# A four-layer model on one core: who copies the turned probability blocks of the second layer's attention

**Profiler page.** How to read it: one execution, slowest core, us unless ns; L and a number is a source line. 1 busy time by engine, 2 the same in 40 slices (tenths; PEclk the granted TensorE clock), 3 DMA queues, 4 the chain that set the end, 5 groups by cost and what they waited for, 6 DMA issues and landing times. The chain is left out here.

```text
span 2393.4 us, 51165 instructions
## 1 busy us (share of the span) xinstructions
PE 2134.4 (89%) x19252; PEld 1325.6 (55%) x19252; DVE 1706.0 (71%) x4929; ACT 1260.7 (53%) x2560; POOL 941.6 (39%) x1175
## 2 busy tenths in 40 slices
PE   5679998998999999999999697799999985899886
PEld 2447777996767777767777575233333333333333
DVE  7666664775666676677666554789999955588895
ACT  2246665565666666666666333167666673323312
POOL 2036665664667733555333122111121110054462
PEclk9689998999999999999999799599999998999998
DMA  6311113214011100000000035211111101000000
GB/s 174 115 52 35 36 33 87 56 32 145 17 36 18 35 2 19 2 19 2 2 2 2 13 102 157 59 36 36 37 39 47 41 6 37 1 0 0 9 9 18
DMA packets 77908, 93.78 MB, mean 39 GB/s; under 512 B 10145, under 2 KB 56242, under 8 KB 76002
## 3 DMA queue, kind: packets, MB, share of 16 engines
q1 hardware_dynamic: 64178, 77.23, 10.7%
q0 software_dynamic: 13488, 13.28, 2.8%
HBM read 54.55 MB, written 35.53 MB: 38 GB/s over the span
## 5 line engine op out<-in xcount | busy, mean ns | idle before, releaser
L1066 ACT ACTIVATE WA<-a_E 128x1024 f32<-128x1024 f32 (+1 forms) x320 | 282.8, 939 | 129.0 <-PE a_E L999 71.3
L979 PE MATMUL a_S<-a_KS,a_QS 54*128 54x512 bf16 (+3 forms) x768 | 202.4, 354 | 37.7 <-DVE a_mx L1101 26.3
L455 POOL TENSOR_SCALAR WA<-WA,a1b_rinv 128x1024 f32<-128x1024 f32 (+3 forms) x192 | 140.5, 747 | 238.5 <-DVE a1b_rinv L750 238.4
L570 PE MATMUL a1b_O<-a1b_PT,WA 128*64 128x128 f32 x3072 | 189.8, 277 | 0.8 <-DVE WA L743 0.8
L570 PEld LDWEIGHTS a1b_O<-a1b_PT,WA 128*64 128x64 f32 x3072 | 166.7, 137 | 40.8 <-issue 34.0
L535 PE MATMUL a1b_B<-a1b_Kf,a1b_Qf 64*128 64x512 f32 (+2 forms) x768 | 186.6, 484 | 1.3 <-DVE a1b_firstmax L737 1.1
L455 POOL TENSOR_SCALAR XR<-XR,a1b_rinv 128x768 f32<-128x768 f32 (+3 forms) x192 | 140.8, 748 | 117.5 <-DVE a1b_rinv L750 117.5
L743 DVE COPY a1b_PT<-a1b_A 128x512 f32<-128x512 f32 x96 | 66.3, 691 | 166.4 <-PE a1b_A L552 166.4
L979 PEld LDWEIGHTS a_S<-a_KS,a_QS 54*128 54x128 bf16 x768 | 53.5, 94 | 207.1 <-DVE a_mx L1101 102.0
L1017 PE MATMUL a_O<-WA,V 128*9 128x512 f32 (+3 forms) x1536 | 160.6, 506 | 0.1
L1099 DVE TENSOR_REDUCE a_mx<-a_S 128x1 f32<-128x512 f32 x256 | 156.9, 682 | 1.7 <-PE a_S L979 1.7
(11 more groups left out here) (497 smaller groups left out, 5411.1 us busy)
## 6 DMA issues: line engine op xcount, KB each, us to landing
WA<-in_w SPq DMA_DIRECT2D x8, 1024.0 KB, 9.1
a_QS<-qstack SPq DMA_DIRECT2D x32, 216.0 KB
a_KS<-kstack SPq DMA_DIRECT2D x32, 216.0 KB
a1b_tb<-tab SPq DMA_DIRECT2D x12, 512.0 KB, 4.8
qstack<-f_parts SPq DMA_DIRECT2D x24, 256.0 KB, 3.9
kstack<-f_parts SPq DMA_DIRECT2D x24, 256.0 KB, 4.1
f_slots<-f1r_zrows SPq DMA_DIRECT2D x9, 516.0 KB
f1t_xs<-f_slots SPq DMA_DIRECT2D x9, 516.0 KB, 7.2
```

What stands on the lines that cost most here:

```text
L455: pool.tensor_scalar(v, v, rinv[:, e, u, part:part + 1], 1.0, ALU.mult, ALU.mult).then_inc(n_sb, 1)
L570: ins = pe.matmul(pO[head, at:at + P], V[p % 2][:, j, head], turned(step, u, part * (TT - e) + j), start=(j == 0), stop=(j == i))
L979: ins = pe.matmul(pS[(at + half) % SB][:, lo:lo + n], QS[s][ROW[half], pair, i * P:(i + 1) * P], KS[s][ROW[half], pair, c * CH:c * CH + n] ...
L1066: act.activation(PT[q % NP][:, :, 0:w], pE[q % 2][:, :, 0:w], ACT.Exp).then_inc(e_sb, 1)
```

**Timings so far.**

| | before |
|---|---|
| time, median of 3 | 2400.52 us (2400.21 to 2401.78) |
| the profiled execution's own time / its span | 2395.25 us / 2393.4 us |
| TensorE (PE) busy, whole span | 2134.4 us (89%) |
| VectorE (DVE) busy | 1706.0 us (71%) |
| ScalarE (ACT) busy | 1260.7 us (53%) |
| GpSimd (POOL) busy | 941.6 us (39%) |
| 572 to 1338 us (the `a1b` steps): PE / DVE / ACT / POOL busy | 749.11 / 530.82 / 496.75 / 403.60 of 766.00 us |
| 145 to 398 us (the `a` steps): PE / DVE / ACT / POOL busy | 243.51 / 168.53 / 163.01 / 168.75 of 253.00 us |

**Computes.**

```python
q, k, v = jnp.einsum('bsx,xMnd->Mbnsd', x, qkv)
a = jnp.einsum('bnsd,bntd->bnst', q, k) * q.shape[-1] ** (-0.5)
cum = jnp.cumsum(rpe_bias[:, :s], axis=-1)
rel = jnp.arange(s)[:, None] - jnp.arange(s)[None, :]
bias = jnp.where(rel >= 0, cum[:, jnp.clip(rel, 0)], PAD)
a = jax.nn.softmax(a + bias, axis=-1)
mix = jnp.einsum('bnst,bntd->bnsd', a, v)
return jnp.einsum('bnsd,ndx->bsx', mix, out_w)
```

**Change tried.** Of the six copies of a step ScalarE now makes four and VectorE two: after the second round of turns ScalarE copies both banks, one after the other. The counts that the waits on `t_sb_a` and `t_sb_d` compare with are adapted; the third round waits for ScalarE alone.

```diff
--- before.py
+++ after.py
@@ -364,7 +364,7 @@
     R = C * HG
     K = P - 1
     UNIT = (TT + 1) * P
-    ROUNDS = 3
+    BY_ACT, BY_DVE = 4, 2
     TILES = ((0, 1, 6, 7), (2, 3, 4, 5))
     wq, wk, wv, wo = ph.sb("wq", [P, P]), ph.sb("wk", [P, P]), ph.sb("wv", [P, P]), ph.sb("wo", [P, P])
     tb = ph.sb("tb", [P, 2, HG, T])
@@ -526,8 +526,8 @@
                     if n == 0 and step:
                         pe.wait_ge(s_sb, step * R - 1 + u)
                     elif n == 1 and step >= 2:
-                        pe.wait_ge(t_sb_a, (step - 2) * ROUNDS + 1)
-                        pe.wait_ge(t_sb_d, (step - 2) * ROUNDS + 1)
+                        pe.wait_ge(t_sb_a, (step - 2) * BY_ACT + 1)
+                        pe.wait_ge(t_sb_d, (step - 2) * BY_DVE + 1)
                     elif n == 1 and step:
                         pe.wait_ge(s_sb, HG + u + 1)
                     elif n == 2:
@@ -540,11 +540,13 @@
                 if r == 0 and step + 1 < ALL:
                     pe.wait_ge(s_sb, (step + 1) * R + 2 * HG)
                 elif r == 0:
-                    pe.wait_ge(t_sb_a, (step - 1) * ROUNDS + 1)
-                    pe.wait_ge(t_sb_d, (step - 1) * ROUNDS + 1)
-                elif r == 2 or step:
-                    pe.wait_ge(t_sb_a, step * ROUNDS + (0, 0, 2)[r])
-                    pe.wait_ge(t_sb_d, step * ROUNDS + (0, 0, 2)[r])
+                    pe.wait_ge(t_sb_a, (step - 1) * BY_ACT + 1)
+                    pe.wait_ge(t_sb_d, (step - 1) * BY_DVE + 1)
+                elif r == 2:
+                    pe.wait_ge(t_sb_a, step * BY_ACT + 3)
+                elif step:
+                    pe.wait_ge(t_sb_a, step * BY_ACT)
+                    pe.wait_ge(t_sb_d, step * BY_DVE)
                 blocks = [(r, k) for k in range(TT)] if r < 2 else [(0, TT), (1, TT)]
                 for j, (u, k) in enumerate(blocks):
                     for h in range(2):
@@ -555,8 +557,8 @@
 
             def values(step):
                 p, e = divmod(step, E)
-                pe.wait_ge(t_sb_a, (step + 1) * ROUNDS)
-                pe.wait_ge(t_sb_d, (step + 1) * ROUNDS)
+                pe.wait_ge(t_sb_a, (step + 1) * BY_ACT)
+                pe.wait_ge(t_sb_d, (step + 1) * BY_DVE)
                 if e == 0:
                     pe.wait_ge(v_sb, p * 2 + 2)
                 if e % 2 == 0:
@@ -669,8 +671,10 @@
                                accum_out=rsum[:, e, u, part:part + 1]).then_inc(p_sb, 1)
 
             def copy(step, r):
-                act.wait_ge(t_ps, step * ROUNDS + r + 1)
+                act.wait_ge(t_ps, step * 3 + r + 1)
                 act.copy(*half(step, r, 0)).then_inc(t_sb_a, 1)
+                if r == 1:
+                    act.copy(*half(step, r, 1)).then_inc(t_sb_a, 1)
 
             def empty(p, h):
                 act.wait_ge(pv_ps, p * E + 2 * h + 2)
@@ -739,7 +743,7 @@
                                          scalar=least, op0=ALU.add, op1=ALU.min, accum_out=peak).then_inc(s_sb, 1)
 
             def copy(step, r):
-                dve.wait_ge(t_ps, step * ROUNDS + r + 1)
+                dve.wait_ge(t_ps, step * 3 + r + 1)
                 dve.tensor_copy(*half(step, r, 1)).then_inc(t_sb_d, 1)
 
             def inverse(step, u):
@@ -777,7 +781,6 @@
                     copy(step, 0)
                     for u in range(HG):
                         bias(step + 2, order[0], u)
-                    copy(step, 1)
                     bias(step + 2, order[1], 0)
                     copy(step, 2)
                     bias(step + 2, order[1], 1)
```

**Outcome.** The kernel needs nearly the same time, 0.36% less.

| | before | after |
|---|---|---|
| time, median of 15 runs | 2400.52 us (2397.23 to 2406.55) | 2393.12 us (2386.54 to 2397.99) |
| ratio | | 0.9964, 95% interval 0.9955 to 0.9973 |
| profiled execution / its span | 2395.25 / 2393.4 us | 2392.97 / 2391.1 us |
| VectorE / ScalarE busy, whole span | 1706.0 / 1260.7 us | 1636.0 / 1318.1 us |

The change made the kernel 7.4 us faster; 22 us were forecast. The copies did move: VectorE lost 70 us of work, ScalarE gained 57 us. The profile of before that stands ahead of the prediction is of an execution in which no signal of a first round of turns was late (what that means follows); the later profiles, of either kernel, have them in most steps in which GpSimd issues an indirect DMA as the round ends.

A forecast was written before the change was run, and what follows sets the result against it. TensorE was taken to bound the kernel where the change acts. A gain of 0.22 us in each of 128 steps, about 28 us, less a fifth, about 22 us, gave 2378 us, range 2367 to 2394 us.

The forecast's parts named there:

- TensorE waits in the third round of turns for VectorE's late copy, and ScalarE would be done earlier.: Second attention stretch: this wait costs 10.7 us in 48 steps; the third round may start 0.25, 0.34, 0.06 us earlier.
- The added copy on ScalarE is swallowed by its idle time, and nothing behind takes the gain back.: After the second round: ScalarE's 0.74 us idle before its last copy absorbs the added 0.58 us; VectorE reaches later work sooner.
- Sum: 0.22 us in each of 128 steps, less a fifth.: All attention steps: about 28 us, cut to about 22 us because steps with a long exponential gain almost nothing.
- The strongest way to the other side: ScalarE's second copy ends after VectorE's would have.: All steps: 896- and 1024-column exponentials make ScalarE's second copy about 0.2 us later, giving 2426 us; slower by over 0.2%: 0.06.
- The three steps from which the gain was read: Second stretch: VectorE's copy ended at 806.46, 814.63, 822.72 us; ScalarE's pair would end at 806.21, 814.29, 822.66 us.

**Why the prediction was right in its mechanism and three times too high in its size.**

The main cause of the measured outcome: the change shortens a step of the attention by 0.13 to 0.34 us, 0.26 us in the mean, but only where GpSimd is not issuing an indirect DMA when a round of turns ends. About half of the 128 steps have one, and there the change gains next to nothing. With 64 indirect gathers replaced by plain loads, the kernel before took 2395.8 us and the changed one 2370.1 us, a gain of 25.7 us; with the gathers in place the gain was 7.4 us, and 4.5 us in the runs beside these.

- *TensorE waits in the third round of turns for VectorE's late copy, and ScalarE would be done earlier.* Right where no indirect DMA is near. (It was the largest wait of TensorE's matmuls that names another engine; its weight loads, which overlap with them, waited longer, 28.4 us in all for VectorE's row maxima.) In steps of the same kind, 8.06 us became 7.72 us. Over the four kinds of step the gains were 0.22, 0.34, 0.34 and 0.13 us; 0.22 us had been forecast as their mean, and 0.26 us came. The forecast counted ScalarE's pair as two full copies of 0.58 us one behind the other; in the trace the second starts 0.47 us after the first (915.56 and 916.03 us).
- *The added copy on ScalarE is swallowed by its idle time, and nothing behind takes the gain back.* Right in those steps but one: the last 62 full steps of the second stretch, which have no indirect DMA, gained 13.6 us together, from a trace of each kernel taken on the same chip. In the odd one ScalarE has, in either kernel, two table loads of 1.28 us before its copies of the second round; with the change the third round waited 2.2 us for its second copy and began 6.46 us after the first turn in place of 5.93, the granted clock was 0.90 in place of 1.00 from 925 to 942 us, and the step took 12.42 us in place of 10.27.
- *Sum: 0.22 us in each of 128 steps, less a fifth.* This is the step that failed: the gain was counted for all 128 steps, and about 62 had it. In the 33 steps before those, 32 of which have indirect gathers, the changed kernel took 275.0 and 277.0 us in its two profiles, the kernel before 274.3 us in the profile that shows late signals: no gain, but a loss of 0.6 to 2.7 us. In the first stretch, where GpSimd scatters rows by indirect DMAs, 23 regular steps went from 185.4 to 184.5 us. The fifth taken off was for long exponentials, not for this.
- *The strongest way to the other side: ScalarE's second copy ends after VectorE's would have.* Foreseen for all steps at 0.2 us, it happened in part of them: beside an indirect DMA ScalarE's pair of copies ended 4.01 us after the first turn, where VectorE's copy had ended at 3.88 us in the kernel before. The cause was not the long exponentials that the forecast named, but the late signal.

The three steps from which the gain was read did have an indirect DMA beside their first round. This is one of them, from the profile of the kernel before that the prediction used:

```profile
802.88 0.72 PE L552 MATMUL a1b_A<-ident,WA 64*128 64x64 f32 x16
802.96 1.59 POOL L1536 DMA_INDIRECT f1acc<-f_outs,f1slot  x1 [0.16 <-issue]
...
803.64 0.58 ACT L673 COPY a1b_PT<-a1b_A 128x512 f32<-128x512 f32 x1
```

The copy starts 0.76 us after the first turn: in that execution the signal was on time in every step, with or without an indirect DMA. So the late signals could not be read from it, and what it showed of these three steps did not hold in the later executions that were profiled.

How a late signal comes about is read from one step of the changed kernel. TensorE turns the first head's blocks from 675.42 us; by the profile they end at 676.14 us. ScalarE and VectorE, both waiting for that signal alone, start at 676.79 and 676.80 us. GpSimd had begun an indirect DMA at 675.53 us. The Trainium skill ("Perfetto Trace Analysis", the section "Tensor Engine Instruction (MATMUL, LD_WEIGHTS)") says that a matmul's end in a profile is estimated, and that its semaphore update is pushed only once PSUM has acknowledged the writes. The trace agrees as far as it goes: between the end that it shows and the start of what it released lay 0.65 us here, and 0.05 us in a step without an indirect DMA.

The late first-round copies push back what is behind them, and ScalarE further than VectorE. In the kernel before, VectorE began its second-round copy 0.72 us after ScalarE in a step without an indirect DMA (912.07 and 911.35 us; 0.62 us in one of the same kind as the next, 938.49 and 937.87 us), and only 0.24 us after it in a step with one (671.27 and 671.03 us). A second copy on ScalarE starts 0.48 us after the first (678.36 and 678.84 us), so it comes before VectorE's would have in a step without an indirect DMA, and after it in a step with one.

That mainly the overlap in time does it, and not the indirect DMAs as such, was tested with all work kept: with the two DMAs of a step begun only after the first and the third round's signals, the second stretch took 749.7 us in place of 762.5, no first-round copy of ScalarE beside these DMAs came late, and the kernel took 2385.1 us beside 2404.4 us for the kernel before. The stretch stayed 9.6 us over the 740.1 us that it took without gathers; 5.1 us of that are in four steps where GpSimd, held up by the moved DMAs, came late with its copy of the next weights. The first stretch grew from 245.4 to 251.1 us: there the moved DMAs held back signals of the second round instead, and two steps waited for weights in the same way. The kernel before was not run with its DMAs moved, so the 19.4 us are not the change's worth alone.

Two things stay open. Why an indirect DMA holds TensorE's signal back was not tried. Nor was it found why the first profiled execution of the kernel before, at 2395.25 us, has the same indirect DMAs at the same places and no late signal, where a later one, at 2403.63 us, has late signals beside nearly all of them; how often each happens is not known.

**What to carry to other kernels.**

A gain per step is multiplied only by the steps that look like the one it was read from: where another engine has a periodic job in some blocks, read one step with it and one without, and in more than one execution: the first profile here showed the job and not what it costs. When two engines that wait for one signal start in the same instant, and well after the signaller's end in the profile (0.65 us here), the signal was late, and neither engine is to blame. Moving a copy to the engine that comes first pays only while it does come first; an event that delays both makes two copies in a row on one engine the longer way.

**What the runs showed of the hardware that was not expected.**

While GpSimd issued an indirect gather, the signal of TensorE's transposes came in most steps about 1.26 us after that DMA's begin (675.53 to 676.79 us; 668.18 to 669.45 us in the kernel before), instead of with the end of the transposes. It did so for gathers that occupied GpSimd for 1.0 us and for those of 1.6 us alike. Of 30 steps of the second stretch in which a gather began within 0.6 us of the first turn, the copies were late in 26 and 27 in the two profiles of the changed kernel, and in 29 and in none in those of the kernel before. In the first stretch, beside indirect scatters, first-round copies began 0.9 to 1.05 us after the first turn instead of 0.76 us. Signals of the second round came late too: with a DMA begun at 220.94 us, turns that end at 221.82 us released ScalarE at 222.29 us. TensorE itself went on in the meantime: the second round began 1.47 us after the first in the late step (676.89 us) and in the one without an indirect DMA (914.86 us).
